# A decoder layer on one core: absorbed values for two batches at a time, and probabilities times values in 64-row products into two banks

## The diff under test

- Absorbed values: the block-diagonal tile goes. A second copy of the latents with the batches of each pair exchanged (swapped_latents, by GpSimd) is added. One product over 64 rows makes one head for two batches; the two halves of the rows make heads m and m + 8, into two banks. There are 8 steps of four products in place of 16 steps of two. The steps inside the second pass of the stack fall away.
- Probabilities times values: per pair of heads two products over 64 rows each, into two banks; VectorE adds both to x, one after the other.
- The sums of absolute feed-forward weights move from VectorE to ScalarE.
- The order of some work between the steps, and the banks, are changed; the second gate product stands before the last tile's probabilities.

```diff
-        absorbed_values = sb("absorbed_values", [P, B, H // 2, D], F32)
+        absorbed_values = sb("absorbed_values", [P, B // 2, 2, H // 2, D], F32)
...
-        latent_blocks = part(arena_u, H // 2 * D, B, 2 * LK)
+        swapped_latents = part(arena_u, H // 2 * D, B * LK)
...
-        KEY_FACTORS, KEYS, VALUE_FACTORS, VALUES = 2, H // 4, H // 4, B * H // 4
+        KEY_FACTORS, KEYS, VALUE_FACTORS, VALUES = 2, H // 4, H // 4, B * H // 8
...
+        def value_bank(n, e):
+            return bank((4 if n % 2 else 6) + e)
+
+        def attn_bank(i, e):
+            return bank(7 if e == 0 else (4, 5, 5, 1, 1, 1, 1, 1)[i])
...
-                    last = nc.scalar.copy(absorbed_values[:, b, 2 * j:2 * j + 2, :], key_bank(n).rearrange("p (m d) -> p m d", m=2))
+                    for e in range(2):
+                        last = nc.scalar.copy(absorbed_values[:, c, e, 2 * j:2 * j + 2, :], value_bank(n, e).rearrange("p (m d) -> p m d", m=2))
...
-                act.wait_ge(blocks_zero, 1)
-                for e in range(2):
-                    last = nc.scalar.copy(latent_blocks[half(e), :, half(e)], bank(6)[half(e), 0:B * LK].rearrange("p (b k) -> p b k", b=B))
-                last.then_inc(blocks_ready, 1)
...
+            def feed_forward_sums(n):
...
+                if n < 2:
+                    last = nc.scalar.activation(ff_absolutes[:, n], ff_w12[:, :, F * n:F * n + F], ACT.Abs, accum_out=ff_sums[:, n:n + 1])
+                else:
+                    r = slice(0, rows(FJ - 1))
+                    nc.scalar.activation(ff_absolutes[r, 2, 0, 0:D], ff_w3[r, FJ - 1, :], ACT.Abs, accum_out=ff_sums[r, 3:4])
+                    last = nc.scalar.activation(ff_absolutes[:, 3].rearrange("p k f -> p (k f)")[:, 0:(FJ - 1) * D],
+                                                ff_w3[:, 0:FJ - 1, :].rearrange("p j d -> p (j d)"), ACT.Abs, accum_out=ff_sums[:, 2:3])
+                last.then_inc(ff_sums_ready, 1)
...
             copy_turned(15)
 
+            for n in range(3):
+                feed_forward_sums(n)
             deviations(4)
...
+            gate(0)
             copy_probs(7, 0)
-            gate(0)
+            gate(1)
             copy_probs(7, 1)
...
+            def swap_latents():
+
+                pool.wait_ge(latent_kv_copied, 1)
+                swapped = swapped_latents.rearrange("p (c e k) -> p c e k", c=B // 2, e=2)
+                latents = kvc[:].rearrange("p (c e k) -> p c e k", c=B // 2, e=2)
+                for e in range(2):
+                    last = nc.gpsimd.tensor_copy(swapped[:, :, e, :], latents[:, :, 1 - e, :])
+                last.then_inc(latents_swapped, 1)
...
+                    place = (m + i // 2) % 2
-                    nc.vector.tensor_tensor(probs[i % 2][:, 8 * m:8 * m + 8, :], bank(3 + m).rearrange("p (h k) -> p h k", k=LK),
+                    nc.vector.tensor_tensor(probs[i % 2][:, place:H:2, :], bank(3 + m).rearrange("p (h k) -> p h k", k=LK),
...
-                nc.vector.tensor_tensor(xs[:, i, :], bank(7)[:, 0:D], xs[:, i, :], ALU.add).then_inc(attn_added, 1)
+                link(nc.vector.tensor_tensor(xs[:, i, :], attn_bank(i, 0)[:, 0:D], xs[:, i, :], ALU.add))
+                nc.vector.tensor_tensor(xs[:, i, :], attn_bank(i, 1)[:, 0:D], xs[:, i, :], ALU.add).then_inc(attn_added, 1)
...
-            feed_forward_sums(0)
...
-            feed_forward_sums(1)
-            feed_forward_sums(2)
...
+            gated(0)
             ternary(5)
-            gated(0)
+            gated(1)
...
-                    last = nc.tensor.matmul(key_bank(n)[:, D * m:D * (m + 1)], latent_blocks[:, b, :], value_factors[:, 2 * j + m, :],
-                                            start=True, stop=True)
+                    pair = slice(2 * LK * c, 2 * LK * (c + 1))
+                    for e, latents in enumerate((kvc[:], swapped_latents)):
+                        last = nc.tensor.matmul(value_bank(n, e)[:, D * m:D * (m + 1)], latents[half(e), pair], value_factors[half(e), 2 * j + m, :],
+                                                start=True, stop=True)
...
                 for m in range(4 * part, 4 * part + 4):
-                    last = nc.tensor.matmul(bank(7)[:, 0:D], probs_T[i % 2][:, P * m:P * (m + 1)], absorbed_values[:, i // 2, m, :],
-                                            start=m == 0, stop=m == H // 2 - 1)
+                    for n in range(2):
+                        last = nc.tensor.matmul(attn_bank(i, n)[:, 0:D], probs_T[i % 2][half(n), P * m:P * (m + 1)],
+                                                absorbed_values[half(n), b // 2, (n + b) % 2, m, :], start=m == 0, stop=m == H // 2 - 1)
...
-            for n in range(16, 19):
-                whole_key_step(n)
+            whole_key_step(16)
+            key_step(17, 0)
             turn_rows(0)
-            whole_key_step(19)
+            key_step(17, 1)
             latent_queries(0)
             turn_stack(1, 0)
             rotary(0)
             multiply(1, 0)
+            pe.wait_ge(key_step_copied, KEY_STEPS)
             rotary(1)
-            whole_key_step(20)
             turn_stack(1, 1)
-            turn_rows(1)
             rotary(2)
             multiply(1, 1)
-            latent_queries(1)
             rotary(3)
             turn_stack(1, 2)
-            whole_key_step(21)
             multiply(1, 2)
             turn_stack(1, 3)
-            whole_key_step(22)
             multiply(1, 3)
...
             rope_scores(0, 1)
+            turn_rows(1)
             turn_stack(1, 5)
+            latent_queries(1)
+            multiply(1, 5)
             rotary(4)
-            multiply(1, 5)
-            whole_key_step(23)
             turn_stack(1, 6)
-            whole_key_step(24)
             multiply(1, 6)
-            whole_key_step(25)
...
             gate_products(0)
+            gate_products(1)
             turn_probs(7, 0)
             turn_probs(7, 1)
             values(7, 0)
             values(7, 1)
             turn_norms(2)
-            gate_products(1)
             gate_products(2)
             gate_products(3)
             gate_products(4)
+            gate_products(5, (0,))
             turn_norms(3)
-            gate_products(5)
+            gate_products(5, (1,))
```

More of the change, by code:

```diff
@@ L107, in build @@
         normed = sb("normed", [P, NT, D], F32)
+        ff_absolutes = sb("ff_absolutes", [P, 4, KD, F], F16)
         stack_inverse = sb("stack_inverse", [P, L], F32)
@@ L134, in build @@
         ctx_T = part(arena_k, H * (2 * KVC + QC), KD, B * LK)
-        absorbed_values_flat = absorbed_values[:, :, :, :].rearrange("p b m d -> p (b m d)")
+        absorbed_values_flat = absorbed_values[:, :, :, :, :].rearrange("p c e m d -> p (c e m d)")
         rot_products = part(absorbed_values_flat, (B * H // 2 - 4) * D, 4, B * LK)
@@ L183, in build @@
         latent_kv_copied = sem("latent_kv_copied")
-        blocks_zero = sem("blocks_zero")
-        blocks_ready = sem("blocks_ready")
+        latents_swapped = sem("latents_swapped")
         key_step_done = sem("key_step_done")
@@ L212, in build @@
         ff_thresholds_ready = sem("ff_thresholds_ready")
+        ff_sums_zero = sem("ff_sums_zero")
         ff_sums_ready = sem("ff_sums_ready")
@@ L284, in latent_bank @@
         def latent_bank(b):
-            return bank((5, 5, 2, 0)[b])
+            return bank((1, 5, 2, 0)[b])
         def rotary_bank(k):
@@ L290, in gate_bank @@
         def gate_bank(n, m):
-            return bank(((0, 1), (2, 5), (6, 7))[n % 3 if n < FJ else n % 2][m])
+            return bank(((0, 5), (2, 4), (1, 7))[n % 3 if n < FJ else n % 2][m])
         def probs_bank(i, part):
@@ L296, in norms_bank @@
         def norms_bank(j):
-            return bank((0, 1, 3, 4)[j]).bitcast(F16).rearrange("p (i c) -> p i c", i=2)
+            return bank((0, 2, 3, 6)[j]).bitcast(F16).rearrange("p (i c) -> p i c", i=2)
         def result(i):
@@ L301, in result @@
                 return bank((7, 0)[i - NT + 2])[:, 0:D]
-            return bank((3, 4, 6)[i // 2])[:, i % 2 * D:i % 2 * D + D]
+            return bank((3, 6, 1)[i // 2])[:, i % 2 * D:i % 2 * D + D]
         block = ctx.enter_context(nc.Block())
@@ L378, in key_copy @@
                 else:
-                    b, j = divmod(n - FIRST_VALUES, H // 4)
-                    if b == B - 1 and j == 0:
+                    c, j = divmod(n - FIRST_VALUES, H // 4)
+                    if c == 1 and j == 0:
                         act.wait_ge(krot_ready, 2)
-                    last = nc.scalar.copy(absorbed_values[:, b, 2 * j:2 * j + 2, :], key_bank(n).rearrange("p (m d) -> p m d", m=2))
+                    for e in range(2):
+                        last = nc.scalar.copy(absorbed_values[:, c, e, 2 * j:2 * j + 2, :], value_bank(n, e).rearrange("p (m d) -> p m d", m=2))
                 last.then_inc(key_step_copied, 1)
@@ L469, in gate @@
```

(118 more changed lines are left out.)

## The program it belongs to

```python
x = x + stack(layernorm(x), W)               # 8 layers: h = quant_act(h) @ quant_weight(W[l]).T
x = x + cross_attention(layernorm(x), ctx, seg, ...)
x = x + ffn(layernorm(x), w1, w2, w3)        # sigmoid(x @ q(w1).T) * (x @ q(w2).T) @ q(w3).T, q ternary

# cross attention: 16 heads of 128, latent width KVC 64, 64 keys per batch
kv_c = ctx @ W_kvc                                     # 4 x 64 x 64
v    = (kv_c @ W_uv).reshape(b, lk, H, HD)
attn = softmax(mask(scores * scale))                   # 4 x 16 x 256 x 64
out  = einsum('bhqk,bkhd->bqhd', attn, v).reshape(b, lq, H * HD) @ W_o

# q of the feed-forward weights
gamma = mean(abs(w)); q(w) = clip(round(w / (gamma + 1e-8)), -1, 1)
```

## Baseline

| what | us |
|---|---|
| time, median of 3 runs | 230.52 (227.89 to 231.93) |
| the profiled execution | 229.13 |
| its span | 227.3 |
| TensorE busy (PE) | 204.6 (90%) |
| VectorE busy (DVE) | 177.3 (78%) |
| ScalarE busy (ACT) | 106.0 (47%) |
| GpSimd busy (POOL) | 36.2 (16%) |

### Profiler output for the unedited kernel

The page is one execution under the profiler, slowest core; times in us unless marked ns, Lnnn a source line. Parts: engine busy times, 40 slices in busy tenths (PEclk is TensorE's granted clock), DMA queues, the critical chain, the costliest instruction groups (busy, mean ns, idle before and its releaser), DMA issues.

```text
span 227.3 us, 4156 instructions
## 1 busy us (share of the span) xinstructions
PE 204.6 (90%) x1568; PEld 143.6 (63%) x1568; DVE 177.3 (78%) x445; ACT 106.0 (47%) x225; POOL 36.2 (16%) x82
## 2 busy tenths in 40 slices
PE   7478867987899999998999989999999968999995
PEld 2355443545586776785867767978787846445553
DVE  1588888899998188897785997998997984896542
ACT  2267986664767375354470431012321336574330
POOL 2015504230011101241030030002123030000000
PEclk9999999999999999999999999999999999999999
DMA  5999900540000000000000000000000000000023
GB/s 205 383 341 426 255 10 3 184 198 0 4 0 0 3 0 3 0 0 3 0 1 3 0 1 3 0 3 0 0 3 0 1 0 3 0 0 3 0 83 102
DMA packets 5987, 12.64 MB, mean 56 GB/s; under 512 B 880, under 2 KB 3696, under 8 KB 5456
## 3 DMA queue, kind: packets, MB, share of 16 engines
q1 hardware_dynamic: 5312, 11.77, 14.5%
q10 hardware_dynamic: 656, 0.62, 0.8%
HBM read 11.34 MB, written 1.05 MB: 54 GB/s over the span
## 4 chain that ended last, share of the span: by engine, by line
PE 38%; DVE 37%; ACT 10%; issue 9%; DMA 3%; POOLq 1%; POOL 1%; SPq 0%; DVEq 0%
PE bank L1431 9%; PE bank L1373 6%; PE bank L1449 4%; PE bank L1253 4%; DVE peak L790 4%; DVE arena_o L869 3%; ACT above_magic L405 3%; DMA arena_a<-w_attn 3%; PE bank L1404 3%; DVE ssum L900 3%; DVE arena_a L869 3%; DVE arena_u L893 2%; PE bank L1347 2%; PE bank L1299 2%; PE bank L1238 2%
## 5 line engine op out<-in xcount | busy, mean ns | idle before, releaser
L405 ACT ACTIVATE above_magic<-bank,round_factor 128x256 f32<-128x256 f32 x56 | 23.6, 474 | 16.7 <-DVE round_factor L808 16.4
L1404 PE MATMUL bank<-absorbed_values,arena_u 128*128 128x256 f32 x128 | 30.2, 383 | 0.9 <-ACT arena_u L449 0.9
L1404 PEld LDWEIGHTS bank<-absorbed_values,arena_u 128*128 128x128 f32 x128 | 23.4, 190 | 4.7 <-ACT arena_u L449 1.9
L1253 PE MATMUL bank<-stack_w,rows_T 128*128 128x256 f16 x144 | 21.2, 274 | 5.3 <-DVE rows_T L814 3.6
L790 DVE TENSOR_REDUCE peak<-bank 128x2 f32<-128x512 f32 x28 | 19.1, 682 | 7.4 <-PE bank L1253 7.2
L671 POOL TENSOR_TENSOR arena_u<-arena_u,srec 128x1024 f32<-128x1024 f32 x8 | 15.2, 1905 | 59.9 <-DVE srec L901 59.9
L1431 PE MATMUL bank<-rows_T,stack_w 128*128 128x512 f16 (+1 forms) x96 | 21.9, 380 | 0.0
L1253 PEld LDWEIGHTS bank<-stack_w,rows_T 128*128 128x128 f16 x144 | 12.2, 97 | 14.0 <-DVE rows_T L814 7.7
L645 POOL TENSOR_TENSOR floor_product<-peak_floor,round_factor 128x2 f32<-128x2 f32 x28 | 8.3, 296 | 76.4 <-DVE round_factor L808 61.4
L1336 PE MATMUL bank<-latent_qT,wqr 96*128 96x256 f32 x64 | 17.0, 390 | 1.2 <-DVE arena_a L869 0.8
L1299 PE MATMUL bank<-arena_u 128*128 128x256 f32 x64 | 17.5, 388 | 0.0
(11 more groups left out here) (137 smaller groups left out, 370.6 us busy)
## 6 DMA issues: line engine op xcount, KB each, us to landing
arena_a<-w_attn SPq DMA_DIRECT2D x8, 256.0 KB, 8.3
arena_o<-w_o SPq DMA_DIRECT2D x2, 1024.0 KB, 12.6
arena_k<-w SPq DMA_DIRECT2D x1, 1408.0 KB, 5.8
arena_k<-w_ukqT SPq DMA_DIRECT2D x1, 1280.0 KB, 10.0
xs<-x SPq DMA_DIRECT2D x4, 256.0 KB, 7.9
out<-xs SPq DMA_DIRECT2D x8, 128.0 KB, 1.7
arena_k<-w SPq DMA_DIRECT2D x1, 640.0 KB, 6.7
row_high<-seg SPq DMA_DIRECT2D x1, 512.0 KB, 9.6
```

Of the source, the lines that this page charges most:

```text
L405: last = nc.scalar.activation(above_magic[:, i, :], src, ACT.Identity, scale=round_factor[:, i:i + 1], bias=MAGIC)
L1253: last = nc.tensor.matmul(tile_product(i), rows_T[:, i, n * P:(n + 1) * P], stack_w[:, q, n // parts, :], start=n == 0, stop=n == parts * ...
L1404: last = nc.tensor.matmul(bank(7)[:, 0:D], probs_T[i % 2][:, P * m:P * (m + 1)], absorbed_values[:, i // 2, m, :], start=m == 0, stop=m == ...
```

## On the chip

Slower: a run takes 4.5% more time than it did.

The kernel after takes 239.88 us, the median of 4 runs (238.16 to 242.43), against 229.59 us for the kernel before (227.89 to 231.93, 4 runs). The ratio is 1.0449, with an interval of 1.0308 to 1.059: slower, where 223.0 us was forecast. The profiled execution is the longest of the four (242.43 us, span 240.6), and the ratio leaves it out as disturbed. A fall of the clock is in all four, though only this one has a trace that shows where: the mean granted clocks are 0.936 (the profiled one), 0.964, 0.943 and 0.957, and 0.998 in the profiled execution before. Worked out from these means and the spans of 236.4 to 240.6 us, that is 17 to 31 us at half clock in each (an estimate).

What follows compares the result with a forecast made beforehand. The prediction took full TensorE behind the stack's first pass and VectorE's chain of waits behind the second as limits. It summed 4.5 + 2.5 - 1 + 1.5 = 7.5 us off 230.5 us: 223.0 us, range 217.5 to 227.5.

Steps and rivals of the forecast that it cites:

- full meant limiting: Behind the first pass of the stack: TensorE full (23.99 of 24.00 us), so taking absorbed-value steps out wins 4.5 us.
- A term put at nothing: First pass of the stack: absorbed-value steps become four half-height products each; the sum gave this no time.
- The pairs of 64-row products: Absorbed values, probabilities times values: halves of a pair overlap; four half-height products take 1.11 us, four full-height 1.99 us.
- The rival of 255 us: Halves not overlapping with 128-column weights: 64 further products, 32 us, ending at 255 us; slower by over 2%: 0.06.
- The weight sums: Weight sums leave VectorE's chain of waits, where they stood with 1.52 and 1.40 us: 2.5 us won.
- The second add: Probabilities times values: a second VectorE add per tile, about 0.28 us, eight times; 1 us counted as lost.
- moved gate product: Second gate product goes into TensorE's idle time of 165 to 190 us: 1.5 us won.

## Afterwards

### Why the prediction was wrong

**Main cause: the granted clock.** The kernel was forecast at 223.0 us and took 239.88 us (ratio 1.0449) because TensorE's clock fell to half for about 20 us in the second pass of the stack. The change took six steps of products out of that pass and at the same time moved the norms of tiles 2 and 3 between steps 3 and 5 of the pass. TensorE was left waiting 1.94 us for a copy that ScalarE could only do after those norms, was busy 2.19 of the 5.00 us from 72 to 77 us, and then ran at a granted clock of 0.50 until 95.5 us, busy 18.25 of 18.50 us. Sixteen rope products took 3.68 us there and 2.00 us at full clock. Between steps 3 and 7 of this pass the profiled execution after lost 9.9 us on the kernel before (+3.62 to +13.52 us). With the old order of that pass put back, and the rest of the change kept, the clock stayed at 1.00 there and the kernel took 229.91 us, ratio 1.0026 (0.9974 to 1.0079). With the new order kept and spare products put where three of the six steps had been, it took 233.11 us: added work, and 6.8 us less time. One of the four executions of that program had a mean clock of 0.957 and took 240.82 us; the other three, at 0.984 to 0.999, took 231.0 to 233.85 us.

**The step that failed first: full meant limiting.** The prediction read 23.99 of 24.00 us busy as a stretch bound by TensorE. It took ten old steps of absorbed values out between the passes and in the second pass, put two new ones in, and counted 4.5 us for that. With the old order of the second pass put back, where the clock is 1.00, the way from step 15 of the first pass to step 8 of the second, in which those ten steps had stood, took 40.24 us in place of 40.44: 0.2 us was won of 4.5. Three of the steps lay on the chain of waits, 0.86 us each; from step 3 to step 8 of the second pass, where they had been, the way took 22.91 us in place of 22.90. TensorE did have less to do (24.80 us in place of 29.20 from 60 to 90 us), and waited instead, 0.7 us at a time for ScalarE's copies and 0.94 us for VectorE. The recurrence, which goes round through TensorE, VectorE and ScalarE, was as long as the way through the full engine, and the steps had filled its waits.

**A term put at nothing: the first pass.** Six of the eight new steps stand in the first pass, where six old ones stood, with four half-height products each in place of two full-height ones. By the prediction's own figures (1.11 us against 0.86) that is 1.5 us more of TensorE's work, and the sum had no term for it. From step 7 to step 15 of that pass the kernel before took 19.94 us and the kernel with the old order of the second pass 20.76, at full clock in both: 0.8 us lost.

**The pairs of 64-row products: right, with a small error.** They overlap: sixteen half-height products took 3.73 us where eight full-height ones took 3.72, and the two halves of a pair of absorbed values started 0.01 us apart. The Trainium skill ("TensorE: Matmul & The Clock Gate", Part 3: Packing small matmuls — row/col tiling) says that products on different tiles of the array run at the same time; the trace agrees. The rival of 255 us, halves one after the other, did not occur. But with the start of the next work included, the round from one tile's scores to the next grew from 10.94 to 11.33 us where TensorE sets the pace, 1.1 us over three rounds.

**The weight sums: off VectorE, hardly off the path.** 2.5 us were counted. In their place VectorE waits 2.22 us for the products that its rotary turns work on; TensorE's own wait there shrank from 0.78 to 0.17 us, so no more than 0.6 us was won. The chain of waits had run through VectorE, but TensorE was nearly as long beside it.

**The second add and the moved gate product: a little better than counted.** Together they were counted at 0.5 us. The idle 1.75 us of TensorE before the last probabilities is gone, and a new wait of 0.53 us for the second add of the last tile came in; from the last scores to the end, with the old order put back, the kernel took 54.29 us in place of 55.26.

Without the fall of the clock the whole change is worth nothing. With the old order put back, the two executions with a mean clock of 0.999 or more took 228.40 and 228.43 us; the four such executions of the kernel before took 228.02 to 228.84 us.

**What the range left out.** No term of the sum dealt with the clock: the 1.00 of the kernel before was carried over to a kernel with other gaps. The one way to end slower that was priced was a way of the array, not of its clock.

### What to carry to other kernels

Work that fills the gaps of a recurrence on TensorE can also be what keeps its clock up: before taking it out or moving it, list the waits that will be left, and look for a stretch where they come together. Here the removal with the old order kept the clock up, and the new order with spare products in half of the places did so in three executions of four; removal and new order together did not. Read a busy share of 100% together with what the engine waits for without the filler; if the pace is set by the round through other engines, removing filler wins nothing, even where it lies on the chain of waits: three steps of 0.86 us on the chain went, and the way got no shorter. When a change that saves work runs slower, look at the granted clock by stretches first, and test with an order put back or with spare products in the gap.

### What was not expected of the hardware

- The clock stayed at half while TensorE was busy for 18.25 of 18.50 us (77 to 95.5 us), most of it f32 score, rope and query products. In the run with only the norms moved on ScalarE it was half from 78 to 88 us, busy 9.27 of 10.00 us. A nearly full busy time in the trace thus stood beside a half clock for 18.5 and 10 us.
- Whether the clock falls differs between executions of one kernel: with the spare products, three of four executions had mean clocks of 0.984 to 0.999 (231.0 to 233.85 us) and one had 0.957 (240.82 us). The kernel before ranges from 0.978 to 1.000 over 13 runs.
- How long TensorE waits for the same transfer of W_o differs between executions, and the clock with it: none and 0.48 us of waiting left it at 1.00, 1.16 us was followed by 0.82 from 28 to 37 us, and 2.28 us by 0.50.
